# Copies of expert weight slices from DMA to VectorE, and six conversions moved out of stage one

### What is the reference?

```python
x = x + attn(layernorm(x))        # x [4, 4096, 1024], 16 heads, RoPE, causal, output projection
h = layernorm(x)
probs = softmax(h @ router_w)     # 8 experts, top 2 for each token, weights renormalised
out = x + sum over the 2 chosen experts e of
      w_e * ((silu(h @ gate_proj[e]) * (h @ up_proj[e])) @ down_proj[e])     # F = 2816
```

### What was edited?

The three DMA copies of a block become nine VectorE copies of 128 x 2048, one behind the other work of each slice from s = 3 on (two at s = 10); `cp` counts by ones. The `ahead` fetches of a block are issued later: slices 0 and 1 at s = 6 and 9 two blocks ahead, slice 2 at s = 1 one block ahead. `add_rows` moves from s = 1 to s = 3. The six casts that GpSimd issued in stage one are gone from there; every later cast moves up by six, and the last six (expert 7) are issued at s = 7 of blocks 1, 4, 7, 10, 13 and 16.

```diff
--- before.py
+++ after.py
@@ -33,7 +33,8 @@
 NE = NB * NS
 ROW = 6144
 NCS = 6
-CAST_AT = [6, 11, 16, 21, 26, 31, 36, 42]
+CAST_AT = [0, 5, 10, 15, 20, 25, 30, 36]
+CAST_IN = {1: 36, 4: 37, 7: 38, 10: 39, 13: 40, 16: 41}
 ER = 2176
 SKIP = 1.0e6
 WBASE = 16512
@@ -324,14 +325,6 @@
                         y.wait_ge(S["ln_b"], tt - 7)
                     y.dma_start(xin[tt // 4 % 2][:, tt % 4, :], x_d[tt * 128:(tt + 1) * 128, :]
                                 ).then_inc(S[f"x{tt % 8}"], 16)
-
-                def copy(b, s):
-
-                    dst, src = (PB, PA) if b % 2 else (PA, PB)
-                    if b >= 2:
-                        y.wait_ge(S["dmm"], NS * (b - 2) + s + 1)
-                    y.wait_ge(S[f"W{src[s]}"], 16 * ((b - 1) // 2 + 1))
-                    y.dma_start(W(dst[s], 0, ROW), W(src[s], 0, ROW)).then_inc(S[f"cp{s}"], 16)
 
                 for tt in range(4):
                     tokens(tt)
@@ -404,13 +397,6 @@
                         T = 4 * X_AT[u][0] + X_AT[u][1]
                         y.wait_ge(S["hbst"], T + 1)
                         y.dma_start(hTok_s[T * 128:(T + 1) * 128, :], hb[:, T % 4, :]).then_inc(S[f"hst{T % 4}"], 16)
-
-                y.wait_ge(S["wmm"], 32)
-                for i in range(4):
-                    y.wait_ge(S[f"xo{i}"], 64)
-                for b in range(1, NB):
-                    for s in range(3):
-                        copy(b, s)
                 y.wait_ge(S["osc"], 16 * NB)
 
             @blk.gpsimd
@@ -551,7 +537,7 @@
                 def ahead(b, s):
 
                     place = (PB if b % 2 else PA)[s]
-                    g.wait_ge(S[f"cp{s}"], 16 * b)
+                    g.wait_ge(S[f"cp{s}"], 3 * b)
                     g.indirect_dma_start(W(place, 0, ROW), None, wf_d[:, :],
                                          bass.IndirectOffsetOnAxis(ap=wixf[:, b:b + 1], axis=0),
                                          element_offset=s * 128 * ROW, bounds_check=last_wf, oob_is_err=False
@@ -593,14 +579,18 @@
                     for s in range(NS):
 
                         g.wait_ge(S["dmm"], NS * b + s + 1)
+                        if s == 7 and b in CAST_IN:
+                            cast(CAST_IN[b])
                         if s == 0 and b + 2 < NB:
                             tokens(b + 2)
-                        if s == 1 and b:
+                        if s == 1 and 1 <= b < NB - 1:
+                            ahead(b + 1, 2)
+                        if s == 3 and b:
                             add_rows(b - 1)
                         if s in (4, 6, 8, 10) and s - 1 < 3 + NCS and b + 1 < NB:
                             pair(b + 1, s - 1)
-                        if s in (2, 3, 4) and b + 2 < NB:
-                            ahead(b + 2, s - 2)
+                        if s in (6, 9) and b + 2 < NB:
+                            ahead(b + 2, s // 3 - 2)
                         if s == 5 and b + 3 < NB:
                             rows_of(b + 3)
                         if s >= 3 + NCS and b + 1 < NB:
@@ -1353,6 +1343,23 @@
                                             psS[b % 2][:, 512 * half:512 * half + 512], tabb[:, b, 1:2].bitcast(F32)
                                             ).then_inc(S["oev"], 1)
 
+                def copy(b, k):
+
+                    s, a = k // 3, 2048 * (k % 3)
+                    dst, src = (PB, PA) if b % 2 else (PA, PB)
+                    if b >= 2:
+                        v.wait_ge(S["dmm"], NS * (b - 2) + s + 1)
+                    v.wait_ge(S[f"W{src[s]}"], 16 * ((b - 1) // 2 + 1))
+                    if b >= 2:
+                        v.wait_ge(S[f"cp{s}"], 3 * (b - 1))
+                    v.tensor_copy(W(dst[s], a, 2048), W(src[s], a, 2048)).then_inc(S[f"cp{s}"], 1)
+
+
+                v.wait_ge(S["wmm"], 32)
+                for i in range(4):
+                    v.wait_ge(S[f"xo{i}"], 64)
+                for k in range(9):
+                    copy(1, k)
                 rows(0)
                 for n in range(NE + 3):
                     b, s = divmod(n, NS)
@@ -1371,6 +1378,10 @@
                         rows(b + 1)
                     if s == 2 and b:
                         result(b - 1)
+                    if s >= 3 and b + 2 < NB:
+                        copy(b + 2, s - 3)
+                        if s == NS - 1:
+                            copy(b + 2, 8)
 
     return nc
 
```

### Where does the old version spend its time?

One profiled execution on the slowest core, in us unless ns is written; L12 is line 12 of the kernel. 1 busy time (PEld: TensorE's weight loads), 2 busy tenths in 40 slices (PEclk: granted clock), 3 DMA queues, 4 the chain that ended last, 5 costly groups with the idle time before them and its releaser, 6 DMA issues.

```text
span 2786.6 us, 42129 instructions; the slowest of 8 cores (2734.8 to 2786.6 us)
## 1 busy us (share of the span) xinstructions
PE 2167.3 (78%) x12823; PEld 1021.7 (37%) x12823; DVE 1043.8 (37%) x2531; ACT 859.5 (31%) x1268; POOL 572.2 (21%) x552
## 2 busy tenths in 40 slices
PE   2348877878788786653887879879879788887998
PEld 1224433334333332221443434334334343333443
DVE  3235465555646557553221212212212222122222
ACT  3335756656566674431110101101101011010111
POOL 1001000000000002322322323323323233232331
PEclk9779999999999997776998989989989899898999
DMA  8977796876959959638788895886977969698641
GB/s 193 157 156 107 111 142 114 130 106 101 140 94 142 137 99 201 182 94 186 204 227 264 231 319 173 232 258 206 280 236 198 320 189 291 215 253 267 206 160 24
DMA packets 125284, 511.68 MB, mean 184 GB/s; under 512 B 48320, under 2 KB 56128, under 8 KB 101760
## 3 DMA queue, kind: packets, MB, share of 16 engines
q0 software_dynamic: 76480, 245.09, 48.0%
q1 hardware_dynamic: 48592, 263.90, 28.8%
HBM read 1216.05 MB, written 103.72 MB: 474 GB/s over the span
## 4 chain that ended last, share of the span: by engine, by line
PE 46%; DMA 26%; DVE 11%; ACT 7%; issue 6%; POOL 1%; DVEq 0%; SPq 0%; another core or an unknown queue 0%; ACTq 0%; POOLq 0%
PE psA L844 19%; DMA W<-wf,wixf 11%; PE psS L871 9%; DMA W<-wbs,wix 7%; PE psF L632 5%; ACT pS L928 5%; DMA W<-W 3%; DMA xin<-x 3%; DVE rec L1091 3%; PE psF L651 3%; PE psA L727 3%; PE psF L766 2%; PE psS L704 2%; ACT kb L920 2%; DVE tp L1032 1%
## 5 line engine op out<-in xcount | busy, mean ns | idle before, releaser
L844 PE MATMUL psA<-W,xT 128*128 128x512 bf16 x3432 | 860.4, 396 | 190.6 <-DMA W<-wbs,wix 124.5
L928 ACT ACTIVATE pS<-psS 128x1024 bf16<-128x1024 f32 (+3 forms) x640 | 539.2, 898 | 256.7 <-PE psS L706 240.6
L1363 DVE TENSOR_TENSOR act<-tg,psA 128x256 bf16<-128x256 f32 x429 | 180.6, 421 | 1098.7 <-ACT tg L995 957.2
L844 PEld LDWEIGHTS psA<-W,xT 128*128 128x128 bf16 x3432 | 343.3, 101 | 639.1 <-issue 269.3
L995 ACT ACTIVATE tg<-psA 128x256 f32<-128x256 f32 x429 | 164.7, 384 | 1314.3 <-PE psA L844 1262.1
L871 PE MATMUL psS<-W,actT 128*128 128x512 bf16 x1716 | 456.2, 390 | 0.1
L727 PE MATMUL psA<-pS,vS 64*128 64x512 bf16 (+3 forms) x2560 | 363.4, 365 | 34.4 <-DVE ts L1084 30.2
L704 PE MATMUL psS<-qT,kT 64*128 64x512 bf16 (+3 forms) x640 | 230.3, 360 | 70.7 <-ACT pS L928 59.1
L706 PE MATMUL psS<-qT,kT 64*128 64x512 bf16 (+3 forms) x640 | 234.0, 366 | 0.0
L555 POOL DMA_INDIRECT W<-wf,wixf x114 | 114.5, 1004 | 522.3 <-DMA W<-W 399.0
L871 PEld LDWEIGHTS psS<-W,actT 128*128 128x128 bf16 x1716 | 154.1, 100 | 108.6 <-issue 12.1
(11 more groups left out here) (137 smaller groups left out, 1735.7 us busy)
## 6 DMA issues: line engine op xcount, KB each, us to landing
W<-W SPq DMA_DIRECT2D x114, 1536.0 KB
wbs<-wf POOLq DMA_DIRECT2D x42, 1536.0 KB, 32.5
cs<-cossin SPq DMA_DIRECT2D x64, 512.0 KB, 17.1
W<-wf POOLq DMA_DIRECT2D x11, 1536.0 KB
xin<-x SPq DMA_DIRECT2D x32, 512.0 KB, 19.4
xb<-x SPq DMA_DIRECT2D x16, 512.0 KB, 10.6
out<-x SPq DMA_DIRECT2D x16, 512.0 KB, 4.6
qT<-qT SPq DMA_DIRECT2D x64, 64.0 KB, 17.5
```

The source lines that it names most:

```text
L844: ins = p.matmul(psA[n % 2][:, :], xT[:, b % 2, dt, :], W(place, 512 * dt, 512), start=(dt == 0), stop=(dt == DT - 1))
L928: s.activation(pS[:, gu % NP, :, c0:512], psS[gu % 2][:, :].rearrange("p (a q) -> p a q", a=2)[:, :, c0:512], AF.Exp, scale=0.125).then_in ...
L1363: v.tensor_mul(act[:, n % 2, :], tg[:, n % 2, :], psA[n % 2][:, 256:512]).then_inc(S["act"], 1)
```

### How fast was the old version?

| | value |
|---|---|
| time, median of 3 runs (lowest to highest) | 2793.8 us (2793.62 to 2805.48) |
| profiled execution: time / span of its slowest core | 2788.11 us / 2786.6 us |
| spans of the 8 cores | 2734.8 to 2786.6 us |
| busy PE, DVE, ACT, POOL | 78%, 37%, 31%, 21% |
| DMA queues: software / hardware, share of 16 engines | 48.0% / 28.8% |
| chain that ended last: PE / DMA / DVE / ACT | 46% / 26% / 11% / 7% |
| W<-W (the copy), SP queue | x114, 1536.0 KB each |
| wbs<-wf (the cast), POOL queue | x42, 1536.0 KB each, median 32.5 us to landing |
| W<-wf,wixf and W<-wbs,wix (the fetches) | x190 and x114 |

### Faster or slower?

Change in run time: -5.5%.

The changed kernel takes 2643.7 us (median) where the kernel before takes 2793.7 us: ratio 0.945, 95% interval 0.9406 to 0.9494, so 150 us or 5.5% are gone. The profiled execution took 2636.48 us, with a span of 2634.9 us on its slowest core.

What follows compares the result with a forecast made beforehand. The prediction took stage one and the expert stage's changes of expert to be bound by DMA. From 2794 us it took 60 for stage one and net 85 for the expert stage: about 2649 us, range 2585 to 2725.

Steps and rivals of the forecast that it cites:

- Stage one: Stage one: without the six casts on the full DMA engines, 60 us of VectorE's 73.5 us wait for x goes.
- Attention: Attention, between stage one and the expert stage: it keeps its casts and its time.
- The six casts in the expert blocks: Expert stage: of the casts' 98 us of DMA about half meets a change of expert; 20 us charged.
- The expert stage: Expert stage: 15 us saved at each of seven changes of expert, 105 in all, less 20 for casts, net 85.
- the later issue: Changes of expert: fetches issued about four slices of 2.7 us later give back part of the 30 us of copying removed.
- the size of the copies: Expert stage: copies alone hold 0.49 of DMA, about 14 us per 30 us block; some 30 us leave each change's queue.
- VectorE's work fits: Expert stage: a copy of 2048 columns takes at most 1.4 us on VectorE and fits in a slice.
- The way to a slower end: Changes of expert: VectorE's copies wait for late fetches, PE loses 30 us at each of seven, about 2944 us; slower 0.06.

### Why the time came out near the forecast, with two steps of it wrong

**The main cause.** The 150 us (2793.7 to 2643.7 us) are waits for DMA, taken out of two stages in three parts. About 56 us came from moving six f32-to-bf16 conversions (casts) out of stage one (2738 us with the casts moved alone). About 36 us came from a new order of the fetches, with those ahead for a new expert behind the fetches that PE needs sooner (2702 us with that order added and the copies still DMAs). About 58 us came from copying on VectorE in place of DMA (2643.7 us with all). Without the cast part the rest of the change gives 2683.6 us. The parts compare kernels timed in different sets of runs, and the kernel before itself took 2793.7 us in one and 2803 us in the other, so each is good to some 10 us.

**Stage one: right, somewhat small.** The forecast was that 60 us of VectorE's 73.5 us wait for x would go. The first expert matmul comes 71 us earlier on core 3, and the wait itself went down almost to nothing, as this part of the answer on tile xin of the changed kernel shows:

```profile
its engine sat idle before it (us, times) until:
  DMA rowd<-rowi: 30.7, 1
  DVE nb L1012: 11.5, 7
  DMA xin<-x: 6.6, 3
```

All but 6.6 us of the wait came back (73.0 us before on this core), so ScalarE and PE, which were to set the pace, took almost nothing of it. Attention kept its time, as forecast: the last token tile is normalised 70.8 us earlier, and the first expert matmul comes 71 us earlier.

**The six casts in the expert blocks: right in size.** 20 us were charged. On core 3 the expert stage is 20 us longer with the casts moved alone, and 27 us longer in the change than in the change without its casts (medians over the cores 18 and 30 us, with a scatter of some 50).

**The expert stage: the sum right, its parts wrong.** The forecast took 30 us of copying out of each of seven changes of expert and gave half back for the later issue of the fetches, 15 us saved per change and 105 in all. With the 20 us for casts that made 85, and 78 us was measured on core 3 (62 to 108 over the cores).

The first wrong step is the later issue, whose net sign was wrong. With the copies kept on DMA, the new fetch times took the kernel from 2738 to 2702 us: a gain of 36 us, 5 per change, not a loss. A loss is in it: PE's wait in the first block of a new expert rose from 123 to 177 us over the seven changes. But its wait in the block before fell from 85 to 5 us, and the forecast had no term for that.

The second wrong step is the size of the copies. In the quiet window the DMA share of 0.49 was put down to the copies alone; without them 0.16 remains, so they held 0.33, or 10 us of each 30 us block, not 14. And the copies moved to VectorE were worth 58 us in time, 8 per change, not 30; PE's wait in the first block of a new expert fell with them from 177 to 115 us. The two errors cancelled, and that the expert stage came out near its forecast is luck.

What the forecast missed could be read in the trace of the kernel before. In the last block of each old expert PE waited, 75 us in all (core 3), for fetches of pairs of slices that moved nothing, as the expert of that block was unchanged. One such pair, issued 1.3 us after an f32 fetch ahead for the new expert and 6.5 us after another, landed 25.66 us after its issue, while the software DMA queue took 95.8% of the DMA engines' time. In a quiet stretch a pair that moved nothing landed in 2.5 us. The page showed a second sign, GpSimd's wait for copies ahead of its f32 fetches:

```profile
L555 POOL DMA_INDIRECT W<-wf,wixf x114 | 114.5, 1004 | 522.3 <-DMA W<-W 399.0
```

GpSimd stood there before it could issue the pairs, so that each was issued a mean of 4.8 us after its place was free (4.6 us with the casts moved). With the fetches ahead at slices 4, 6 and 8, behind the pairs, that mean fell to 1.1 us, the wait for copies fell from 352.0 to 80.8 us, and the kernel took the time of the one with the late fetches (2704.5 against 2702.0 us), though they started up to four slices sooner. So the gain is that the pairs no longer stand behind the fetches ahead. Whether GpSimd's wait at the issue or the place in the DMA queue weighs more is open, as every run moved both; the one pair followed here was issued 3.2 us after its place was free and then took 25.66 us to land.

The page "Perfetto Trace Analysis" of the Trainium skill (section Tensor Engine Instruction) calls ScalarE, VectorE and GpSimd strict FIFO; by that rule the fetch of a pair cannot pass the waiting fetch ahead of it. The trace agrees: in the chain of the kernel before, the pair is issued 2.0 us after a copy of 9.60 us has ended, behind the fetch that waited for that copy.

**VectorE's work fits: right.** At most 1.4 us was allowed for a copy of 2048 columns; it took 0.69 us. With all copies from block 2 on left out the kernel took 2632.9 us, so they cost about 11 us together, a difference that is not clear of the noise.

**The way to a slower end: real, but cheap.** The rival said that a copy in VectorE's order would stand for a late fetch and that PE would lose 210 us with it. VectorE did stand 155.9 us, in 36 waits. It cost no more than about those 11 us, where the rival had 210. The reading is that the fetch for which it waits is on the same full DMA engines that PE would have waited for next: with the copies left out, PE's wait for VectorE fell from 18.6 to 0.5 us and its wait for weights rose from 117.6 to 134.0 us (core 3).

### What carries over to other kernels?

A fetch that moves nothing still takes its place in line: look at what stands ahead of it, both the waits of the engine that issues it and the transfers of the DMA queue that it joins, and put the fetches that are needed first in front. A copy inside SBUF by DMA is not free when the DMA engines are full at the wrong moment; an engine that is 37% busy can take it, if it sits behind the work of the slice and not ahead of it. A wait in program order can cost far less than its idle time where the waiting engine's consumer is bound by the same resource, so price it by leaving the work out.

### What did the runs show of the hardware?

VectorE copies 128 x 2048 bf16 from SBUF to SBUF in 683 ns (median of 342; the line and tile answer of the changed kernel):

```profile
L1355 DVE COPY W<-W x342: 673/683/909, 1229.5 to 2562.3; 128x2048 bf16<-128x2048 bf16 x171
```

With a mean of 692 ns that is close to the time of its copy of half as many columns out of PSUM: 128 x 1024 bf16 took a mean of 682 ns in the kernel before (xT<-psF). The page "VectorE: DVE Perf Modes" of the Trainium skill (section Why PSUM operands drop a tier) has any PSUM operand capped at a slower mode, as a mode that needs both SBUF read ports is closed to it; the two rows agree with that.

The page "SBUF — State Buffer" of the Trainium skill (section SBUF: two separate sides) warns that a VectorE operation in a two-port mode locks GpSimd out while it is to write the descriptors of its DMAs. The trace agrees, with a small effect. GpSimd's issue of a pair takes a mean of 1031 ns and at most 1577 ns in the changed kernel, against 1006 and at most 1052 ns with the copies left out (core 3). All 12 issues over 1060 ns overlap a copy in time, and without the copies there are none; the copies as a whole cost about 11 us:

```profile
L558 POOL DMA_INDIRECT W<-wbs,wix x114: 984/991/1577, 1279.8 to 2592.5; - x114
```

A fetch that moves nothing can take as long as those ahead of it in its DMA queue: 25.66 us behind two f32 fetches, 2.5 us in a quiet stretch.
